# A vision tower with window attention, retention and experts: the v rows spread straight into their final tile, another token order in x, and new steps and banks

**Profile.** The page is one execution under the profiler, slowest core; times in us unless marked ns, Lnnn a source line. Parts: engine busy times, 40 slices in busy tenths (PEclk is TensorE's granted clock), DMA queues, the critical chain, the costliest instruction groups (busy, mean ns, idle before and its releaser), DMA issues.

```text
span 862.0 us, 21516 instructions
## 1 busy us (share of the span) xinstructions
PE 805.2 (93%) x6948; PEld 577.4 (67%) x6948; DVE 653.3 (76%) x1992; ACT 521.0 (60%) x1141; POOL 622.6 (72%) x914
## 2 busy tenths in 40 slices
PE   2678999999999999999999999999999999998885
PEld 1578777766777677776776667776677766765442
DVE  3566668887788878888788887888878887796642
ACT  2435556766767667676667667676676766755432
POOL 3333667778877797777877788777887778877664
PEclk9985889999999999999999999999999999999998
DMA  2403534563445534554345543455444553344440
GB/s 71 150 25 92 174 118 162 206 213 119 159 167 186 192 96 148 200 186 166 111 161 195 187 148 131 161 189 193 128 152 161 184 197 107 140 158 178 173 178 11
DMA packets 77870, 130.86 MB, mean 152 GB/s; under 512 B 51392, under 2 KB 62144, under 8 KB 77632
## 3 DMA queue, kind: packets, MB, share of 16 engines
q1 hardware_dynamic: 77760, 129.49, 44.3%
HBM read 118.97 MB, written 7.26 MB: 146 GB/s over the span
## 4 chain that ended last, share of the span: by engine, by line
PE 69%; DVE 13%; issue 4%; POOL 1%; ACT 0%; POOLq 0%; DVEq 0%; ACTq 0%
PE up L702 20%; PE down L709 18%; DVE v_heads L1022 7%; PE bank L533 5%; PE bank L507 3%; PE bank L638 3%; PE bank L600 3%; PE bank L494 2%; PE bank L628 2%; PE bank L587 2%; PE bank L723 2%; PE bank L545 2%; DVE rot_cos L1078 2%; DVE rot_sin L1079 2%; PE bank L553 2%
## 5 line engine op out<-in xcount | busy, mean ns | idle before, releaser
L1313 POOL TENSOR_TENSOR hidden<-hidden,gate_rows 128x448 f32<-128x448 f32 (+1 forms) x232 | 259.7, 1121 | 59.5 <-ACT hidden L905 59.3
L905 ACT ACTIVATE hidden<-up,packed_experts 128x448 f32<-128x448 f32 (+1 forms) x232 | 144.3, 622 | 176.9 <-PE up L702 176.2
L1177 DVE SCALAR_TENSOR_TENSOR hidden<-up,up_bias_neg,gate_rows 128x448 f32<-128x448 f32 (+1 forms) x232 | 155.2, 669 | 126.0 <-PE up L702 123.8
L709 PE MATMUL down<-hidden,packed_experts 128*64 128x448 f32 (+1 forms) x928 | 204.4, 547 | 0.0
L702 PE MATMUL up<-x_split,up_wh 128*128 128x448 f32 (+1 forms) x464 | 190.3, 411 | 7.6 <-DVE hidden L1177 7.4
L702 PE MATMUL up<-x_split,up_wl 128*128 128x448 f32 (+1 forms) x464 | 170.8, 368 | 0.0
L702 PEld LDWEIGHTS up<-x_split,up_wh 128*128 128x128 f32 x464 | 88.8, 191 | 49.2 <-issue 29.8
L709 PEld LDWEIGHTS down<-hidden,packed_experts 128*64 128x64 f32 x928 | 55.6, 137 | 69.1 <-issue 54.3
L1022 DVE COPY v_heads<-v_landed 128x1792 f32<-128x1792 f32 x28 | 95.4, 3408 | 0.9
L702 PEld LDWEIGHTS up<-x_split,up_wl 128*128 128x128 f32 x464 | 89.5, 193 | 4.2
L1278 POOL TENSOR_TENSOR rstd<-var_eps,half_power 112x4 f32<-112x4 f32 (+1 forms) x87 | 87.1, 1001 | 6.8
(11 more groups left out here) (144 smaller groups left out, 1708.2 us busy)
## 6 DMA issues: line engine op xcount, KB each, us to landing
gate_rows<-gates_hbm SPq DMA_DIRECT2D x112, 896.0 KB, 5.8
x_in<-in_x SPq DMA_DIRECT2D x56, 112.0 KB, 2.6
k_heads<-k_sb SPq DMA_DIRECT2D x224, 14.0 KB, 2.3
v_landed<-v_hbm SPq DMA_DIRECT2D x224, 14.0 KB, 1.9
v_hbm<-v_tok SPq DMA_DIRECT2D x28, 112.0 KB, 2.1
rotary<-in_rotary SPq DMA_DIRECT2D x7, 448.0 KB, 3.5
out_y<-h SPq DMA_DIRECT2D x28, 112.0 KB, 2.0
packed_experts<-in_experts SPq DMA_DIRECT2D x1, 1640.0 KB, 7.5
```

The source lines that it names most:

```text
L709: last = mm(down_ps[64 * half:64 * half + 64, 0:width(n)], down_w[:, e], hidden[:, (EXPERTS * n + e) % HIDDEN_BUFS, 0:width(n)], start=Fal ...
L905: A(hidden[:, (EXPERTS * n + e) % HIDDEN_BUFS, 0:width(n)], up_ps[e % 2][:, 0:width(n)], ACT.Relu, bias=up_bias[:, e:e + 1]).then_inc(relu ...
L1177: dve.scalar_tensor_tensor(hidden[:, (EXPERTS * n + e) % HIDDEN_BUFS, 0:w], up_ps[e % 2][:, 0:w], up_bias_neg[:, e:e + 1], gate_rows[:, e, ...
L1313: TT(middle, middle, gate_rows[:, e, 0:w], ALU.mult).then_inc(gated_pool, 1)
```

**Timings so far.**

| what | value |
|---|---|
| time, median of 3 runs (lowest to highest) | 867.58 us (867.33 to 868.8) |
| profiled execution: own time, span | 863.78 us, 862.0 us |
| TensorE matmul (PE) busy | 805.2 us, 93% |
| VectorE (DVE) busy | 653.3 us, 76% |
| GpSimd (POOL) busy | 622.6 us, 72% |
| ScalarE (ACT) busy | 521.0 us, 60% |
| transfers: the data queue's share of 16 engines | 44.3% |
| transfers: packets, and those under 512 B | 77870, 51392 |

**Task.**

```python
qkv = roll(xt @ w1.T + b1)                       # split in Q, K, V by window (16 tokens) and head (8 channels)
wei = einsum('bhijpe,bhijqe->bhijpq', Q, K) / sqrt(8) + pos_emb[rel] + shift_masks
h = einsum('bhijpq,bhijqe->bhijpe', softmax(wei), V) @ w2.T + b2
h = concatenate([cls_tok, h])
# retention: n = layernorm(h); rope and a causal decay mask D
h = h + ((rope(n @ W_Q) @ rope(n @ W_K).T) * D) @ (n @ W_V)
# experts: x = layernorm(h); gates are the softmax of the two highest logits
moe = sum_k w_k * expert_k(x)                    # expert_e(x) = relu(x @ w1_e + b1_e) @ w2_e + b2_e
h = h + layernorm(x + moe) * gamma + beta
```

**Patch.** The store of v and its eight reads are laid out so that each head's 8 channels (32 bytes) of each of 28 (window, quarter) places are one run that lands in `v_heads` itself. `v_landed` and VectorE's copy are gone. For this the host gives the tokens of each quarter block in another order (the window last instead of first), and ScalarE undoes that order when it copies q and k out of PSUM; its copy of v no longer reorders. The steps of all engines and the bank of each product are laid out anew, and the waits in `free` follow the new banks.

```diff
 STEPS = 128
-PE_AT = dict(qk=31, v=60, scores=101, probs=157, values=(169, 170), out=210, xn=249, rqk=273, rv=339,
-             rscores=335, state=354, near=361, far=370, x2=414, gate=439, turned=488, open=573, up=(518, 520,
-             560, 566, 577, 581, 592, 593, 600, 601, 614, 615, 619, 620, 636, 638), down=(603, 612, 631, 632,
-             640, 643, 645, 660), fold=679)
-ACT_AT = dict(x=2, k=24, q=26, v=39, exp=107, probs=150, values=166, out=179, norm1=223, xn=240, move_k=284,
-              kt=324, rv=327, norm2=394, x2=407, exp_gate=440, gates=478, relu=(537, 542, 552, 562, 589, 605,
-              612, 628), total=656, norm3=681)
-DVE_AT = dict(line_up=143, softmax=112, normalise=136, stats1=232, xn=268, rotate=272, mask=357, state=367,
-              residual=376, stats2=385, x2=430, top=444, ids=453, gates=491, gated=(533, 563, 576, 611, 614,
-              621, 627, 643), added=673, stats3=690)
-POOL_AT = dict(x=17, shift=104, normalise=125, root1=192, rotate=274, root2=365, base=472, diff=412,
-               weights=434, gated=(531, 543, 546, 572, 577, 593, 619, 624), root3=663, finish=677)
-SP_AT = dict(x=15, k=0, v_out=5, v=33, gates_out=440, gates=(450, 505, 506, 504), store=647)
-BANK = dict(qk=0, v=0, scores=3, probs=4, values=4, out=1, xn=4, rq=1, rk=2, rv=0, kt=3, rscores=2, state=0,
-            ret=2, x2=3, gate=1, turned=1, fold=2)
+PE_AT = dict(qk=61, v=49, scores=120, probs=179, values=(208, 211), out=230, xn=263, rqk=277, rv=359,
+             rscores=356, state=364, near=377, far=388, x2=412, gate=458, turned=490, open=576, up=(531, 532,
+             552, 572, 574, 605, 610, 613, 616, 617, 624, 626, 636, 639, 650, 651), down=(597, 621, 645, 652,
+             656, 657, 658, 667), fold=690)
+ACT_AT = dict(x=0, k=30, q=31, v=16, exp=133, probs=150, values=165, out=213, norm1=252, xn=259, move_k=289,
+              kt=350, rv=352, norm2=390, x2=393, exp_gate=422, gates=490, relu=(524, 538, 558, 560, 611, 621,
+              641, 644), total=647, norm3=687)
+DVE_AT = dict(softmax=117, normalise=150, stats1=209, xn=263, rotate=282, mask=317, state=355, residual=380,
+              stats2=384, x2=424, top=428, ids=436, gates=450, gated=(535, 545, 560, 570, 585, 623, 634, 659),
+              added=681, stats3=683)
+POOL_AT = dict(x=12, shift=107, normalise=142, root1=179, rotate=273, root2=377, base=490, diff=420,
+               weights=424, gated=(534, 555, 557, 558, 584, 620, 622, 644), root3=675, finish=684)
+SP_AT = dict(x=41, k=34, v_out=5, v=115, gates_out=430, gates=(440, 496, 441, 536), store=678)
+BANK = dict(qk=0, v=4, scores=4, probs=1, values=4, out=0, xn=1, rq=2, rk=0, rv=2, state=2, ret=3, x2=3, gate=1,
+            turned=3, fold=2, kt=3, rscores=2)
 SLOTS_MORE = 5
...
-        v_tok = sb("v_tok", [CT, HEADS, HD, 4])
-        v_landed = sb("v_landed", [128, WPT, HEADS, HD, 4])
+        v_tok = sb("v_tok", [CT, 4, HEADS, HD])
         v_heads = sb("v_heads", [128, WPT, 4, HEADS, HD])
         logits = sb("logits", [128, 4, HEADS, QUERIES])
...
-            for s, lag, first, per in uses:
+            for readers, lag, first, per in uses:
                 if first <= n - lag <= LAST:
-                    eng.wait_ge(s, per * (n - lag + 1 - first))
+                    for s in readers:
+                        eng.wait_ge(s, per * (n - lag + 1 - first))
                     return
 
 
...
             def w_store_v(n):
                 sp.wait_ge(v_copied, n)
                 sp.dma_start(v_hbm[n - 1],
-                             v_tok[:].rearrange("p h d t -> p (h d t)")).then_inc(v_stored, 16)
+                             v_tok[:].rearrange("p t h d -> p (t h d)")).then_inc(v_stored, 16)
 
             def w_spread_v(n):
                 if n >= 2:
-                    sp.wait_ge(v_heads_ready, n - 1)
+                    sp.wait_ge(av_done, 2 * (n - 1))
                 else:
                     sp.wait_ge(filled, FILLED_V)
                 sp.wait_ge(v_stored, 16 * n)
-                rows = v_hbm[n - 1].rearrange("(k q) (h x) -> q k h x", q=QUERIES, h=HEADS)
+                rows = v_hbm[n - 1].rearrange("(q k) (t h d) -> q (k t) h d", q=QUERIES, h=HEADS, d=HD)
                 for h in range(HEADS):
-                    sp.dma_start(v_landed[QUERIES * h:QUERIES * (h + 1), :, h].rearrange("p k d t -> p k (d t)"),
-                                 rows[:, :, h]).then_inc(v_landed_in, 16)
+                    sp.dma_start(v_heads[QUERIES * h:QUERIES * (h + 1), :, :, h].rearrange("p k t d -> p (k t) d"),
+                                 rows[:, :, h]).then_inc(v_heads_in, 16)
...
-                free(pe, n, (state_ready, 3, 0, 1), (v2_ready, 3, 0, 1), (v_copied, 1, 1, 1), (q_ready, 1, 1, 2))
+                free(pe, n, ((rot_ready,), 2, 0, 1), ((h1_ready,), 2, 1, 1), ((q_ready,), 1, 1, 2))
...
-                    pe.wait_ge(v_heads_ready, n)
-                    free(pe, n, (probs_t_ready, 0, 1, 1), (xn_split_ready, 1, 0, 1), (att_t_ready, 1, 1, 2))
+                    pe.wait_ge(v_heads_in, 16 * HEADS * n)
+                    free(pe, n, ((v_copied,), -1, 1, 1), ((max_ready,), 0, 1, 1), ((att_t_ready,), 1, 1, 2))
...
-                free(pe, n, (rot_ready, -3, 0, 1),
-                     (h2_ready, -2, 0, 1),
-                     (att_ready, -2, 0, 1),
-                     (moe_added, 1, 0, 1))
+                free(pe, n, ((rot_ready,), -3, 0, 1),
+                     ((state_ready,), -2, 0, 1),
+                     ((v2_ready,), -2, 0, 1),
+                     ((att_ready,), -2, 0, 1),
+                     ((moe_added,), 1, 0, 1))
...
+            def by_window(ap):
+
+
+                return ap.rearrange("p (a q k) -> p a k q", a=2, q=QUERIES)
+
             def w_evac_k(n):
 
                 act.wait_ge(qk_done, n)
@@ -773,7 +794,8 @@
                     act.wait_ge(k_heads_in, 16 * HEADS * (n - 1))
                 out = bank[BANK["qk"]]
                 for half in range(2):
-                    A(k_sb[64 * half:64 * half + 64, :], out[64:128, half * HALF:(half + 1) * HALF], ACT.Identity,
+                    A(k_sb[64 * half:64 * half + 64, :].rearrange("p (a k q) -> p a k q", a=2, q=QUERIES),
+                      by_window(out[64:128, half * HALF:(half + 1) * HALF]), ACT.Identity,
                       bias=qk_bias[64:128, 1:2]).then_inc(k_copied, 1)
 
             def w_evac_q(n):
@@ -785,17 +807,15 @@
                 out = bank[BANK["qk"]]
                 for half in range(2):
                     rows = slice(64 * half, 64 * half + 64)
-                    A(q_zero[rows, :, half, :],
-                      out[0:64, half * HALF:(half + 1) * HALF].rearrange("p (w q) -> p w q", q=QUERIES),
-                      ACT.Identity, bias=qk_bias[0:64, 0:1]).then_inc(q_ready, 1)
+                    A(q_zero[rows, :, half, :].rearrange("p (a k) q -> p a k q", a=2),
+                      by_window(out[0:64, half * HALF:(half + 1) * HALF]), ACT.Identity,
+                      bias=qk_bias[0:64, 0:1]).then_inc(q_ready, 1)
 
             def w_evac_v(n):
                 act.wait_ge(v_done, n)
                 if n >= 2:
                     act.wait_ge(v_stored, 16 * (n - 1))
-                A(v_tok[:].rearrange("p h d t -> p t h d"),
-                  bank[BANK["v"]][0:CT, 0:256].rearrange("p (t h d) -> p t h d", t=4, h=HEADS),
-                  ACT.Copy).then_inc(v_copied, 1)
+                A(v_tok[:].rearrange("p t h d -> p (t h d)"), bank[BANK["v"]][0:CT, 0:256], ACT.Copy).then_inc(v_copied, 1)
 
...
-            def w_line_up_v(n):
-
-
-                dve.wait_ge(v_landed_in, 16 * HEADS * n)
-                if n >= 2:
-                    dve.wait_ge(av_done, 2 * (n - 1))
-                CP(v_heads[:], v_landed[:].rearrange("p k h d t -> p k t h d")).then_inc(v_heads_ready, 1)
-
...
-                    for n in at(DVE_AT["line_up"], 1): w_line_up_v(n)
...
-            pool.memset(v_landed[:], 0.0).then_inc(filled, 1)
+            pool.memset(v_heads[:], 0.0).then_inc(filled, 1)
...
-    a["x"] = x.transpose(0, 2, 1, 6, 3, 5, 4, 7).reshape(ALL_BLOCKS, EMB, BT)
+    a["x"] = x.transpose(0, 2, 1, 6, 3, 4, 7, 5).reshape(ALL_BLOCKS, EMB, BT)
```

More of the change, by code:

```diff
@@ L242, in build_tower @@
         v_stored = sem("v_stored")
-        v_landed_in = sem("v_landed_in")
-        v_heads_ready = sem("v_heads_ready")
+        v_heads_in = sem("v_heads_in")
         s_done = sem("s_done")
@@ L489, in w_project_v @@
                     pe.wait_ge(setup, SETUP_WINDOW)
-                free(pe, n, (q_ready, 0, 1, 2), (state_ready, 3, 0, 1), (v2_ready, 3, 0, 1), (v_copied, 1, 1, 1))
+                free(pe, n, ((max_ready,), 1, 1, 1), ((att_t_ready,), 2, 1, 2), ((v_copied,), 1, 1, 1))
                 out = bank[BANK["v"]]
@@ L501, in w_scores @@
                 pe.wait_ge(k_heads_in, 16 * HEADS * n)
-                free(pe, n, (k_dec_ready, 2, 0, 1), (x2_split_ready, 3, 0, 1), (max_ready, 1, 1, 1))
```

(50 more changed lines are left out.)

**After the run.** Change in run time: +10.3%.

The changed kernel takes 953.93 us (median of 4 runs, 952.82 to 956.22) against 867.46 us before (median of 4, 856.27 to 868.8): a ratio of 1.1032 (95% interval 1.0937 to 1.1126), 10% slower, 86 us.

A forecast was written before the change was run, and what follows sets the result against it. TensorE was taken to bound the kernel where the change acts. 867.6 us minus 6 for the rot_sin wait, with start and end unchanged and no new wait from packets, gave about 861.5 us, range 850 to 876 us.

The forecast's parts named there:

- the removed copy: VectorE's queue: 28 copies of 3.41 us go, about 95 us of busy time, for which TensorE hardly waits.
- the added packets: Data queue: 75,264 more packets from 32-byte runs, at most 5,900 engine-us, share from 44% to some 87%.
- the steady part: Between 400 and 700 us: at most 2.14 us in 300, about 0.7%, to give back unless TensorE's work changes.
- start and end: Where fewer blocks overlap: taken as unchanged, because a block's length in steps hardly moves.
- no new wait of TensorE: TensorE at the reads of v: none expected, as they have almost a slot before the values need them.
- TensorE's wait for rot_sin: Expert-sum transposes wait for the bank rot_sin releases, 25 times, 6.7 us; to fall to near nothing, minus 6 us.
- The strongest way to the other side: Packets delay gate rows and k; TensorE waits 0.5 us in each of 28 blocks: 14 us, 875 us; slower 25%.
- almost a slot: Time the reads of v were said to have before the values need them; no size in us given.

**Why the prediction was wrong.**

Forecast were 861.5 us and a small gain; measured were 953.93 us, 86 us more than before.

**The main cause** is where the new steps put the gates' cast on VectorE: behind the start of three GpSimd instructions that run back to back (the final addition and two gated products). VectorE's 112x64 cast, 0.21 us before, is held until the last of them ends and takes 2.92 us; TensorE's gate transposes wait 2.0 us for it; and after this wait TensorE's granted clock falls from 1.00 to 0.50, its lower level of 1.2 GHz, which costs 1.7 us more. A block takes 30.72 us in place of 27.23. With two GpSimd products moved out of that run and nothing else, the cast took 0.74 us and the kernel 881.27 us; with one of them moved, 1.84 us and 897.45 us.

The Trainium skill, page "SBUF — State Buffer", section "SBUF: two separate sides", has this mechanism: GpSimd and certain VectorE instructions share a port pair that is "an exclusive lock, not a bandwidth split". By that rule a VectorE instruction in a mode that uses two ports, or one with two inputs in SBUF against a GpSimd instruction that reads SBUF, is fully blocked while the holder's instruction lasts. The traces agree: the cast ended 0.05 us after GpSimd's run, and with the cast replaced by an addition of two tiles, in the same place, that took 2.95 us, ended 0.08 us after the run, and the kernel took 956.67 us. They show more than a hold by one instruction: the cast stays held through two and three that follow each other without a gap. That is not so at every such boundary: VectorE's product just before (112x128, two inputs) was done 0.15 us after the end of the gated product under which it had started, with GpSimd's next instruction already under way. Which boundary lets VectorE in is open. That the port is what holds VectorE is the page's account; the runs show whose end releases it.

**Only the removed copy and the added packets were priced, and the rest taken as unchanged.** This is the step that failed. The new steps and banks had no term in the sum: for the steady part the prediction gave no reason, and for start and end only that the length of a block in steps hardly moves. It expected no new wait of TensorE. The runs showed 59.8 us of new waits for the gates, with a lower clock after each in the steady part; the span grew by 76 us in the steady blocks and by 15 us in the last ones. The prediction did not ask beside which GpSimd instructions each short VectorE instruction on TensorE's path would now stand. The trace of the kernel before held the warning, VectorE's timeline first and then GpSimd's:

```profile
414.20 0.99 DVE L1149 CAST top_id<-top_idx 112x8 f32<-112x8 uint32 x1
...
414.02 1.15 POOL L1313 TENSOR_TENSOR hidden<-hidden,gate_rows 128x448 f32<-128x448 f32 x1 [0.22 <-ACT hidden L905]
```

A cast of 112x8 elements takes 0.99 us, and ends 0.02 us after a gated product under which it started. In the changed kernel, with no GpSimd instruction beside it, the same cast takes 0.17 us.

**TensorE's wait for rot_sin was to go, minus 6 us, with start and end unchanged.** Right in kind, small in size. The wait went in the changed kernel too, from 6.7 us to nothing that is listed. With the direct spread alone on the old steps and banks the kernel took 849.44 us against 865.26, 16 us less. The profiled executions, 842.4 against 862.0 us of span, show where: 22 steady blocks give 22 x 0.36 = 8 us, and the second output leaves 11 us sooner. The start was not unchanged: the clock is 0.75 and 1.00 from 75 to 100 and from 100 to 125 us, where it was 0.62 and 0.86 before.

**The steady part was to give back at most 0.7%, TensorE's idle 2.14 us in 300.** With the direct spread alone a block fell from 27.23 to 26.87 us, by 1.3%. The idle time is 0.19 us of these 0.36; the rest is time in which TensorE counted as busy, and no run shows what shortened it.

**The 75,264 further packets were bounded by the mean of 0.079 us, for a share of up to 87%.** The bound held and was far too wide: the share is 45.0%. The queue's time grew from 0.443 x 16 x 862.0 = 6110 engine-us to 0.450 x 16 x 951.0 = 6847, so a further packet cost 0.010 us. The mean of 0.079 us had been set by the 112 transfers of gate rows, of 896 KB each, most of the queue's 129.49 MB.

**The strongest way to the other side was to be packets that hold up the gate rows and k, 875 us.** It was the wrong rival for the outcome; with the direct spread on the old steps all packets are there, and the kernel is 1.5% faster than before (849.44 us).

**The reads of v were said to have almost a slot before the values need them.** That was too much for the new steps. SyncE's queue issues them behind gate rows that wait for GpSimd: in the changed kernel the eight reads are issued from 431.3 to 438.3 us, and the last one lands 2.4 us after its start, at some 440, for values matmuls that start at 442.0. That is 10.7 us from the first read, about a third of a block, and 2 us to spare at the end. While the cast set the pace this cost nothing (reads issued earlier, alone: 958.53 us). With the two products moved the 2 us are gone (in one block the last read is issued at 192.0 us and lands at 194.3, and the values matmuls start at 194.4), and these matmuls waited 11 times, 11.8 us in all; issuing the reads earlier as well took the kernel from 881.27 to 865.08 us.

What is left: with both faults mended (two products moved, reads issued earlier) the new steps give 865.08 us, 16 us more than the old steps with the same spread of v. The traces put most of it at the start and the end: the third output after the first leaves at 196.8 us against 187.5, and from the last steady output to the end it is 125 us against 117. Which steps do that was not tried.

**What to carry to other kernels.**

When steps are laid out anew, list for each short VectorE instruction on the critical path what GpSimd runs beside it: here an instruction of 0.2 us took 2.9, as long as the rest of GpSimd's gapless run. Look in the trace before for short VectorE instructions that are long already beside GpSimd. Price a wait of the bounding engine with the clock that follows it, which here nearly doubled a wait of 2 us. When two changes come together, run each alone: here the spread of v was worth 1.5%, and the new steps lost that and 10% more. Behind the wait that ends last a second one may stand.

**What the runs showed of the hardware.**

Not every GpSimd instruction holds VectorE. In the kernel before, VectorE's timeline and then GpSimd's:

```profile
420.01 0.21 DVE L1164 CAST gates<-gates 112x64 fp32r<-112x64 f32 x1
...
419.98 1.01 POOL L1278 TENSOR_TENSOR rstd<-var_eps,half_power 112x4 f32<-112x4 f32 x1
```

The same cast ran in 0.21 us while GpSimd was in a power of 112x4 elements that lasts 1.01 us; the products of 128x448 hold it to their end. No run shows why.

A wait of TensorE of 2.0 us, once in 30.7 us, was followed by a granted clock of 0.50 for some 3 us in every steady block. With one of GpSimd's products moved the wait was about 1 us in each block: the clock stayed at 1.00 in most of them, and at 0.99 over the long stretch. The Trainium skill, page "TensorE: Matmul & The Clock Gate", section "Terms", names the lower state: 4/8 is half rate. The trace agrees with 0.50.

Runs of 32 bytes, four times as many, raised the median landing of a 14 KB read from 1.9 to 4.5 us in the changed kernel, but only to 2.5 us with the same runs on the old steps. By that run some 0.6 of the 2.6 us came from their size, and the rest from where they stand among the other transfers.
